# Attention scores computed on eight TensorE tiles and copied out of PSUM by ScalarE

### What does this kernel compute?

```python
# layer 0
q, k, v = split(conv1x1(groupnorm(x), W_qkv))    # q: 8x8 windows; k, v: 12x12 windows, stride 8
q = q * DH ** -0.5                               # HEADS, DH = 4, 32
attn = einsum('bnd,bmd->bnm', q, k)
attn = attn + rel_pos_emb(q, rel_height, rel_width) + FIXED_MASK
out = einsum('bnm,bmd->bnd', softmax(attn), v)
x = x + conv1x1(out, W_out)
# layer 1
x = x + conv3x3(groupnorm(x) * tile_mask) + bias
```

### What was edited?

A score matmul now takes two heads instead of four. The block-diagonal queries are 32 columns wide instead of 64, a matmul reads 64 of the 128 rows of TensorE and writes 32 partitions, and there are 32 of them per group instead of 16. Row half r (heads 2r and 2r+1) writes to bank r of one PSUM tile of two banks; before there were two tiles of one bank, used in turn. ScalarE copies all 432 columns of the group's scores, position columns included, into one of three SBUF buffers; before, VectorE copied the 144 position columns out and read the rest from PSUM in its addition. VectorE now adds in SBUF, and GpSimd reads the position columns there. VectorE's eviction of the queries writes half as many elements.

```diff
-QB = C // 2
+HT = HEADS // 2
+RT = HT * DH
+QB = HT * QN
 QBW = QB * PAR * NW
...
-            rel = sb("rel", 2 * PAIRS * 2 * RN, F32, pb)
             prod = sb("prod", 2 * PAIRS * KS * QS, F32, pb)
             brel = sb("brel", 2 * PAIRS * KS, F32, pb)
             erel = sb("erel", NS, F32, pb)
-            sp_ = sb("scores", 2 * NS, F32, pb)
+            SC = PAIRS * KR
+            SBUFS = 3
+            sp_ = sb("scores", SBUFS * SC, F32, pb)
...
-            ps_s = [ps("ps_s0"), ps("ps_s1")]
+            ps_s = ps("ps_s", 1024)
...
+            def scores_at(n):
+
+                return view(sp_, 0, 128, n % SBUFS * SC, [[KR, PAIRS], [1, KN]])
...
-                            need(pe, sem["s2_done"], n - 1)
+                            need(pe, sem["s_out"], n)
                             ub = slot % 2
-                            for pr in range(PAIRS):
-                                py, wj = divmod(pr, GW)
-                                for px in range(2):
-                                    p, w = 2 * py + px, GW * g + wj
-                                    s_at = ps_s[g % 2][px * QB:(px + 1) * QB, pr * KR:(pr + 1) * KR]
+                            for wj in range(GW):
+                                w = GW * g + wj
+                                for p in range(PAR):
                                     qc = ub * QBW + (p * NW + w) * QB
                                     kc = ub * KU + (p * NW + w) * KR
-                                    last = pe.matmul(s_at, qb[:, qc:qc + QB], kf[:, kc:kc + KR], start=True, stop=True)
+                                    for r in range(2):
+                                        own = slice(r * RT, (r + 1) * RT)
+                                        s_at = ps_s[p * QB:(p + 1) * QB, r * 512 + wj * KR:r * 512 + (wj + 1) * KR]
+                                        last = pe.matmul(s_at, qb[own, qc:qc + QB], kf[own, kc:kc + KR],
+                                                         start=True, stop=True)
                             last.then_inc(sem["s_mm"], 1)
...
-                                py, px = divmod(p, 2)
                                 for hd in range(HEADS):
+                                    r, ht = divmod(hd, HT)
                                     o_at = ps_o[DH * hd:DH * hd + DH, p * 64:(p + 1) * 64]
                                     v_at = vf[0:KV, par * 512 + p * C + DH * hd:par * 512 + p * C + DH * hd + DH]
-                                    p_at = view(pt, 0, KV, par * 1024 + py * 512 + px * QB + hd * QN,
+                                    p_at = view(pt, 0, KV, par * 1024 + r * 512 + p * QB + ht * QN,
                                                 [[128, GW], [1, QN]])
...
-                        if on(n, GT):
-                            dve.wait_ge(sem["s_mm"], n + 1)
-                            need(dve, sem["prod_done"], n - 1)
-                            dve.tensor_copy(view(rel, 0, 128, b0 * PAIRS * 2 * RN, [[2 * RN, PAIRS], [1, 2 * RN]]),
-                                            view(ps_s[g % 2], 0, 128, KN, [[KR, PAIRS], [1, 2 * RN]])
-                                            ).then_inc(sem["rel_out"], 1)
...
-                            need(dve, sem["norm_done"], n - 2)
-                            dve.tensor_tensor(by_pair(sp_, b1), view(ps_s[1 - g % 2], 0, 128, 0, [[KR, PAIRS], [1, KN]]),
+                            dve.tensor_tensor(scores_at(n - 1), scores_at(n - 1),
                                               view(erel, 0, 128, 0, [[KN, PAIRS], [1, KN]]), ALU.add
                                               ).then_inc(sem["s2_done"], 1)
...
-                            dve.tensor_tensor(view(qb, 0, 128, vh * QBW + p * NW * QB, [[QB, NW], [QN, HEADS], [1, QN]]),
-                                              view(ps_q, 0, 128, 0, [[QN, NW], [0, HEADS], [1, QN]]),
-                                              view(own_head, 0, 128, 0, [[0, NW], [1, HEADS], [0, QN]]), ALU.mult
+                            dve.tensor_tensor(view(qb, 0, 128, vh * QBW + p * NW * QB, [[QB, NW], [QN, HT], [1, QN]]),
+                                              view(ps_q, 0, 128, 0, [[QN, NW], [0, HT], [1, QN]]),
+                                              view(own_head, 0, 128, 0, [[0, NW], [1, HT], [0, QN]]), ALU.mult
                                               ).then_inc(sem["qb_done"], 1)
...
+                        if on(n, GT):
+                            act.wait_ge(sem["s_mm"], n + 1)
+                            need(act, sem["norm_done"], n - 2)
+                            act.copy(view(sp_, 0, 128, n % SBUFS * SC, [[GW * KR, 2], [1, GW * KR]]),
+                                     view(ps_s, 0, 128, 0, [[512, 2], [1, GW * KR]])
+                                     ).then_inc(sem["s_out"], 1)
...
-                            act.activation(sp_[:, b1 * NS:(b1 + 1) * NS], sp_[:, b1 * NS:(b1 + 1) * NS], ACT.Exp,
+                            act.activation(scores_at(n - 1), scores_at(n - 1), ACT.Exp,
                                            scale=alpha[:, 0:1]).then_inc(sem["exp_done"], 1)
...
-                            pool.wait_ge(sem["rel_out"], n + 1)
+                            pool.wait_ge(sem["s_out"], n + 1)
                             need(pool, sem["b_done"], n)
                             for ax in range(2):
 
                                 last = pool.tensor_tensor(
                                     view(prod, 0, 128, ax * PAIRS * KS * QS, [[KS * QS, PAIRS], [QS, KS], [1, QS]]),
-                                    view(rel, 0, 128, b0 * PAIRS * 2 * RN + ax * RN, [[2 * RN, PAIRS], [1, KS], [1, QS]]),
+                                    view(sp_, 0, 128, n % SBUFS * SC + KN + ax * RN, [[KR, PAIRS], [1, KS], [1, QS]]),
                                     view(shift, 0, 128, ax * QS, [[0, PAIRS], [0, KS], [1, QS]]), ALU.mult)
                             last.then_inc(sem["prod_done"], 1)
...
-        "own_head": (part[:, None] // DH == np.arange(HEADS)).astype(np.float32),
+        "own_head": (part[:, None] // DH % HT == np.arange(HT)).astype(np.float32),
```

More of the change, by code:

```diff
@@ L94, in conv_preact_program @@
         shift = sb("shift", 2 * QS, F32)
-        own_head = sb("own_head", HEADS, F32)
+        own_head = sb("own_head", HT, F32)
         edge = sb("edge", 2 * STRIPS, F32)
@@ L383, in conv_preact_program @@
         with ExitStack() as pb:
-            names = ("zf_done", "zh_done", "zl_done", "q_mm", "k_mm", "kf_done", "qb_done", "s_mm", "rel_out", "prod_done",
+            names = ("zf_done", "zh_done", "zl_done", "q_mm", "k_mm", "kf_done", "qb_done", "s_mm", "s_out", "prod_done",
                      "b_done", "e_done", "s2_done", "max_done", "sub_done", "exp_done", "sum_done", "rcp_done",
@@ L516, in project, with transposes @@
                     last.then_inc(sem["k_mm"], 1)
-                def transposes(m, par, py):
-                    if py == 0:
+                def transposes(m, par, r):
+                    if r == 0:
                         pe.wait_ge(sem["norm_done"], m + 1)
@@ L525, in transposes @@
                     for wj in range(GW):
-                        at = par * DB + (py * GW + wj) * DSLOT - WK * wj
+                        at = par * DB + (r * GW + wj) * DSLOT - WK * wj
                         last = pe.transpose(ps_t[0:KV, wj * 128:(wj + 1) * 128], d[:, at:at + KV], ident[:])
@@ L638, in body @@
                         b1 = 1 - b0
-                        nn = slice(b0 * NS, (b0 + 1) * NS)
                         n8 = slice(b0 * PAIRS, (b0 + 1) * PAIRS)
-                        by_pair = lambda t, b: view(t, 0, 128, b * NS, [[KN, PAIRS], [1, KN]])
                         if on(n - 1, GT):
@@ L648, in body @@
                             dve.wait_ge(sem["exp_done"], n - 1)
-                            dve.tensor_reduce(ssum[:, n8], by_pair(sp_, b0), AX.X, ALU.add
+                            dve.tensor_reduce(ssum[:, n8], scores_at(n - 2), AX.X, ALU.add
                                               ).then_inc(sem["sum_done"], 1)
-                        if on(n, GT):
-                            dve.wait_ge(sem["s_mm"], n + 1)
-                            need(dve, sem["prod_done"], n - 1)
-                            dve.tensor_copy(view(rel, 0, 128, b0 * PAIRS * 2 * RN, [[2 * RN, PAIRS], [1, 2 * RN]]),
-                                            view(ps_s[g % 2], 0, 128, KN, [[KR, PAIRS], [1, 2 * RN]])
-                                            ).then_inc(sem["rel_out"], 1)
                         if on(n - 2, GT):
@@ L681, in body @@
                             need(dve, sem["sub_done"], n - 2)
-                            dve.tensor_reduce(smax[:, b1 * PAIRS:(b1 + 1) * PAIRS], by_pair(sp_, b1), AX.X, ALU.max
+                            dve.tensor_reduce(smax[:, b1 * PAIRS:(b1 + 1) * PAIRS], scores_at(n - 1), AX.X, ALU.max
                                               ).then_inc(sem["max_done"], 1)
@@ L842, in body @@
```

(5 more changed lines are left out.)

### What did one profiled run look like?

The page is one execution under the profiler, slowest core; times in us unless marked ns, Lnnn a source line. Parts: engine busy times, 40 slices in busy tenths (PEclk is TensorE's granted clock), DMA queues, the critical chain, the costliest instruction groups (busy, mean ns, idle before and its releaser), DMA issues. The chain is left out here.

```text
span 3659.1 us, 127418 instructions
## 1 busy us (share of the span) xinstructions
PE 3488.3 (95%) x51726; PEld 2482.9 (68%) x51726; DVE 3380.6 (92%) x5653; ACT 2975.8 (81%) x5323; POOL 2576.1 (70%) x3343
## 2 busy tenths in 40 slices
PE   0799999999999999999999999999799999999999
PEld 0588888888888878788888888888444444444444
DVE  9799999999999999999999999999699888888887
ACT  0799999999999989899999999998577777777774
POOL 1677777777777777677777777777555666665654
PEclk9999999999999999999999999999899999999999
DMA  9344444444434433333333333333333433443332
GB/s 396 109 136 124 115 132 133 119 121 133 131 118 123 127 87 101 84 104 104 97 90 104 104 94 94 104 101 83 119 140 145 155 155 146 154 155 144 154 155 84
DMA packets 497157, 464.06 MB, mean 127 GB/s; under 512 B 10176, under 2 KB 469824, under 8 KB 478144
## 3 DMA queue, kind: packets, MB, share of 16 engines
q1 hardware_dynamic: 496576, 455.92, 39.2%
HBM read 321.40 MB, written 134.48 MB: 125 GB/s over the span
## 5 line engine op out<-in xcount | busy, mean ns | idle before, releaser
L1080 POOL TENSOR_TENSOR sb_tf<-sb_cf 128x1024 f32<-128x1024 f32 x256 | 610.1, 2384 | 415.8 <-DVE sb_tl L1061 386.4
L527 PE MATMUL ps_t<-sb_ident,sb_d 128*108 128x128 f32 x4096 | 662.6, 284 | 8.2 <-ACT sb_pt L752 7.1
L574 PEld LDWEIGHTS ps_s<-sb_kf,sb_qb 128*64 128x64 f32 x16384 | 519.2, 138 | 170.4 <-issue 166.2
L703 DVE TENSOR_TENSOR sb_qb<-ps_q,sb_own_head 128x1024 f32<-128x1024 f32 x512 | 621.0, 1213 | 10.5 <-PE ps_q L509 10.4
L835 POOL TENSOR_TENSOR sb_erel<-sb_brel 128x288 f32<-128x288 f32 x512 | 351.2, 686 | 381.4 <-DVE sb_brel L645 379.7
L966 PE MATMUL ps_c<-sb_th,sb_wc_h 128*128 128x512 f16 x1536 | 586.7, 382 | 23.9 <-DVE sb_tl L1061 23.8
L574 PE MATMUL ps_s<-sb_kf,sb_qb 128*64 128x54 f32 x16384 | 585.8, 225 | 1.6 <-DVE sb_scores L676 1.6
L966 PE MATMUL ps_c<-sb_tl,sb_wc_h 128*128 128x512 f16 x1536 | 585.5, 381 | 0.0
L966 PE MATMUL ps_c<-sb_th,sb_wc_l 128*128 128x512 f16 x1536 | 585.3, 381 | 0.0
L865 POOL TENSOR_TENSOR sb_zl<-sb_zf,sb_zh 128x396 f16<-128x396 f32 x512 | 480.8, 939 | 78.1 <-ACT sb_zh L818 78.0
L851 POOL TENSOR_TENSOR sb_prod<-sb_rel,sb_shift 128x192 f32<-128x192 f32 x1024 | 502.5, 512 | 0.0
(11 more groups left out here) (136 smaller groups left out, 8282.4 us busy)
## 6 DMA issues: line engine op xcount, KB each, us to landing
sb_xb<-rows SPq DMA_DIRECT2D x128, 780.0 KB, 7.3
sb_xc<-x SPq DMA_DIRECT2D x64, 1280.0 KB, 5.3
sb_x<-rows SPq DMA_DIRECT2D x128, 512.0 KB, 4.0
x<-sb_x SPq DMA_DIRECT2D x128, 512.0 KB, 3.8
out<-sb_oc SPq DMA_DIRECT2D x64, 1024.0 KB, 3.9
sb_abuf<-rows SPq DMA_DIRECT2D x16, 2048.0 KB, 11.7
sb_st<-rows SPq DMA_DIRECT2D x64, 512.0 KB, 5.1
sb_raw<-wconv SPq DMA_DIRECT2D x1, 576.0 KB, 3.8
```

What stands on the lines that cost most here:

```text
L527: last = pe.transpose(ps_t[0:KV, wj * 128:(wj + 1) * 128], d[:, at:at + KV], ident[:])
L574: last = pe.matmul(s_at, qb[:, qc:qc + QB], kf[:, kc:kc + KR], start=True, stop=True)
L703: dve.tensor_tensor(view(qb, 0, 128, vh * QBW + p * NW * QB, [[QB, NW], [QN, HEADS], [1, QN]]), view(ps_q, 0, 128, 0, [[QN, NW], [0, HEADS ...
L1080: pool.tensor_tensor(tf[:, k * TF:(k + 1) * TF], view(cf, 0, 128, c0 + ra * W, [[2 * W, PAIRROWS], [1, W]]), view(cf, 0, 128, c0 + rb * W, ...
```

### How long did it take before?

| | |
|---|---|
| time, median of 3 runs | 3662.57 us (3662.37 to 3662.8) |
| profiled execution, span | 3659.1 us |
| TensorE busy (PE) | 3488.3 us, 95% |
| VectorE busy (DVE) | 3380.6 us, 92% |
| ScalarE busy (ACT) | 2975.8 us, 81% |
| GpSimd busy (POOL) | 2576.1 us, 70% |

### Did it help?

Faster: a run takes 1.1% less time than it did.

The changed kernel takes 3621.24 us (median of 4 runs, 3619.36 to 3628.67) against 3662.47 us before. The ratio is 0.9893, 95% interval 0.9879 to 0.9907: 1.07% faster, 41 us. All of it comes from the attention phase. The first matmul of the convolution starts at 2595.5 us of the profiled execution instead of 2637.1, and the convolution takes as long as before.

What follows compares the result with a forecast made beforehand. TensorE bounds the attention phase at 4.81 us a group; with the change ScalarE binds at about 4.7. Saving 0.11 us for 512 groups, about 55 us, gives 3,610 us, range 3,555 to 3,740.

Steps and rivals of the forecast that it cites:

- Where TensorE stood: Attention phase, 2000 to 2500 us: TensorE busy all 500 us and the bound, VectorE 464, ScalarE 452; 4.81 us a group.
- TensorE's new cost: Scores of a group: 64 records at 8 to 12 ns, 0.5 to 0.8 us instead of 1.08; TensorE 4.3 to 4.5.
- The condition: Score matmuls: the eight tiles really run side by side, giving 8 to 12 ns a record.
- The strongest way to be slower: Scores at 18 to 20 ns a record take 1.2 us; TensorE 4.93 us or more, kernel near 3,730; slower 0.35.
- ScalarE as the new bound: Attention groups: the 432-column copy adds about 0.42 us net, so ScalarE takes over as bound at about 4.7 us a group.
- the sum: Attention phase: ScalarE's 4.34 busy us a group becomes 4.77; at about 4.7, 0.11 us less for 512 groups, about 55 us.
- the step from 4.77 to "about 4.7": ScalarE's group time: some busy time is latency that vanishes once it never waits, though its load is uneven between groups.
- VectorE "only loses work": Attention phase: VectorE loses half of the query eviction and the small copy; not the bound, so that alone brings nothing.

### Why was the prediction right, and what its sum left out?

**The main cause.** The kernel became 41 us faster because the scores of a group cost TensorE, which was full, 0.76 us instead of 1.08. Two runs show it. With everything of the change in place, but each score matmul reading all 128 rows, the scores took 0.98 us and the kernel 3660.82 us, as before the change. With the old four-head matmuls and only ScalarE's copy added, the kernel took 3699.55 us: slower than the 3662.47 of before, with TensorE 100% busy between 2000 and 2500 us. The copy is the price, the tiles are the gain.

**Where TensorE stood.** "TensorE bounds the kernel in the attention phase" was read from its 500 busy us in a stretch of 500 and from VectorE's 464 in the same stretch. This held. The conclusion that relief of VectorE alone brings nothing was not tested by itself. It agrees with the run that read all 128 rows, in which VectorE's load fell from 4.47 to 4.11 us a group and no time was gained, though ScalarE's copy was added there too.

**TensorE's new cost.** The prediction was 0.5 to 0.8 us a group, 8 to 12 ns a record, if eight tiles run side by side, and a TensorE pace of 4.3 to 4.5 us a group. Measured were 0.76 us, 11.8 ns and 4.51 us. The condition was too simple. With all of one row half ahead of the other the scores took 0.85 us, with all 128 rows 0.98 us, and with the old, wider tiles 1.08. No single step makes them cheap; narrower tiles, half height and alternation each bring about 0.1 us.

**The strongest way to be slower.** The prediction had short matmuls paced at the 18 to 20 ns a record of the output product. That pace was measured with 64 streamed columns; with 54 columns and even with all rows the scores ran at 15.3 ns a record, and as the change has them at 11.8. The way did not come about. With all rows, though, the whole gain was gone (3660.82 us): it hung on 0.22 us a group.

**ScalarE as the new bound.** The copy was put at 0.52 us, 0.42 net; it measured 0.54 and 0.41. A group was put at about 4.7 us, and it took 4.70 between 2000 and 2500 us with ScalarE 98% busy. With three quarters of the value eviction left out the kernel took 3590.22 us, 31 less: the load does bind. The busy time a group came to 4.60 us, not the 4.77 of the sum. The durations of its rows add up to 4.91 us a group before and 5.68 after, so neighbours now overlap by 1.1 us a group instead of 0.55. That the step from 4.77 to "about 4.7" came out right is in part luck: it was a judgement and not a sum. And 4.70 holds for the fastest stretch alone; from the first group to the last the mean went from 4.84 to 4.76 us, 0.08 us for each of 512 groups, which gives the 41 us.

**The term that was missing.** The sum gave 0.11 us for each of 512 groups, 55 us, and 41 came. The sum knew of one new bound, and there were two. The other is the fetch of TensorE's own instructions, which the sum put at nothing. TensorE has a third more records and got gaps in which it waited for no engine, 36.3 us from 300 to 2490 us of the changed kernel, none before. Its instructions come in packets of 256, each of the 49 gaps stands where one packet ends and the next begins, and TensorE goes on 1.2 to 1.7 us after the landing of a packet. The packets it waited for took no longer than the others (1.15 us against 1.10 in the median) but began late: 2.4 to 4.3 us after TensorE had started on the 256 instructions before, the others after 0.95 us. So a late packet is usable some 5.0 to 6.8 us after that start (an estimate: the delay, 1.15 us and about 1.4 us added up). TensorE uses up a packet in 4.7 us now, so a late one holds it up; before it took 6.6 us over one, so that nearly all came in time.

With the load of the attention input cut from 780 to 195 KB a unit, and the same instructions, the gaps fell to 15.0 us and the kernel to 3600.93 us. The gap time shows from 200 to 1000 us above all (18.7 us in 800, against 11.7 in the 1000 from 1500 to 2500), where the second image's data is loaded too. That the gaps are fetches, and that transfers make them longer, is shown; by which step a transfer delays the start of a packet is not. The Trainium skill (Runtime: NRT & Kernel Launch, Instruction fetch mechanics) says that each engine's instructions are streamed in 16 KiB blocks by its own DMA queue, the next block being fetched while the current one runs, "mostly hidden". The trace agrees with the packet size and with the queue of its own. That the fetch is hidden held before the change and not after it.

**Where the rest of the saving went.** TensorE's pace fell from 4.82 to 4.51 us a group, 0.31 us x 512 = 159 us, and 41 us came out. With ScalarE relieved and the loads short, 79 us more appeared (3542.1 us), which leaves about 39 us. Of these, 23 us are idle time of TensorE that even this kernel has and the old one had not (35.5 us from 300 to 2490 us against 12.5): 14.7 us for instructions and 20.7 us for other engines, most of that (17 us) between 1000 and 1500 us, where the first image gives way to the second. No run gives a name to the rest, about 16 us. The Trainium skill (TensorEngine Tiling (Array Packing), PSUM Bottleneck) warns that tiling speeds TensorE up and not the evacuation of PSUM, so that the copy may become the bottleneck; ScalarE's rise from 90% to 98% busy is a case of it.

**VectorE "only loses work".** This step was wrong. The addition of the position logits, 447 ns with the scores in PSUM, took 805 ns with both sources in SBUF. VectorE still fell from 4.47 to 4.09 us a group, and TensorE waited 7.0 us for it from 300 to 2490 us against 5.3 before, so the error cost next to nothing here; no run changed the addition alone.

**What the hit is worth.** The direction, the new bound and its 4.7 us a group were reasoned and came out. The forecast of 3,610 us was 11 us too fast; the instruction fetch, which it left out, is enough to cover that, since shorter loads alone took 20 us off. The range of 3,555 to 3,740 us also held a kernel 2% slower than before, so that it was met says little.

### What carries over to other kernels?

When one engine is 100% busy and the next ones stand at 90%, a saving on the first is worth at most the distance to the second; add to each rival engine what the change gives it before multiplying by the number of groups. Splitting matmuls into more and smaller tiles also multiplies instructions, so look afterwards for idle time without a releaser on that engine. Number the engine's instructions: gaps that stand a whole number of 256 instructions apart are waits for the next packet of them, and shorter or fewer transfers beside them can help. When relief of one limit brings less than its rows say, relieve the suspected pair together: here 31 and 20 us alone were 79 us together.

### What did the runs show of the hardware that was not expected?

- TensorE waited for its own instructions, up to 2.0 us at a time, with 64 score records a group (a packet of 256 instructions used up in 4.7 us) and never with 32 (6.6 us). The waits fell from 36.3 to 15.0 us when one transfer per unit shrank from 780 to 195 KB. In each of the six other runs with this number of instructions, every such wait (15 to 48 us in all) stood at a boundary of 256 instructions too.
- A VectorE addition of 288 columns from two SBUF tensors took 406 ns at the least and 796 in the median; with one source in PSUM it was 404 to 459 ns every time. Before and after (ns: least, median, most):

```profile
L676 DVE TENSOR_TENSOR sb_scores<-ps_s,sb_erel x512: 404/447/459, 123.7 to 2598.3; 128x288 f32<-128x288 f32 x171
L676 DVE TENSOR_TENSOR sb_scores<-sb_scores,sb_erel x512: 406/796/914, 124.2 to 2557.3; 128x288 f32<-128x288 f32 x171
```

  The timeline of the changed kernel, GpSimd and VectorE:

```profile
2203.29 0.67 POOL L848 TENSOR_TENSOR sb_d<-sb_scores,sb_srcp 128x288 f32<-128x288 f32 x1 [0.27 <-DVE sb_srcp L661]
...
2203.47 0.80 DVE L676 TENSOR_TENSOR sb_scores<-sb_scores,sb_erel 128x288 f32<-128x288 f32 x1
```

  The addition starts under GpSimd's multiplication and ends 0.31 us after that one's end at 2203.96. So do 507 of the 512 additions, all of them 311 to 319 ns after that end; the five that start beside an idle GpSimd take 406 to 459 ns. Before the change 508 additions started under the same multiplication and took 447 ns in the median. With both sources in SBUF the addition thus waits for GpSimd to end, and with one in PSUM it does not. The Trainium skill (SBUF — State Buffer, SBUF: two separate sides) states that a VectorE operation with two SBUF inputs and a GpSimd operation that reads SBUF take a shared pair of ports by an exclusive lock. The trace agrees.
- The pace of small float32 score matmuls of 54 columns, per record: 34 ns on two tiles of 64 columns' width, 15.3 on four of 32 at full height, 13.2 at half height one half after the other, 11.8 with the halves alternating.
